# Spreading gamma and beta by TensorE, and low-rank factors without their zero rows, in an eight-core sequence block

### What is the reference?

```python
h = x @ W_in.T + b_in                       # per token, 1024 wide
s = s * decay + B_p * h_t;  y_t = C_p * s   # scan over the tokens
out = y @ W_out.T + b_out
x = layernorm(x + layernorm(out) * gamma + beta)
Wq = clip(round(W / scale), -128, 127) * scale,  scale = max|W| / 127
h = gelu(x @ Wq_fc.T + b_fc + 2 * (x @ A_fc.T) @ B_fc.T)      # 4096 wide, rank 16
x = layernorm(x + h @ Wq_proj.T + b_proj + 2 * (h @ A_proj.T) @ B_proj.T)
```

### What was edited?

`bet` and `gam` are no longer loaded by two broadcasts of 512 KB. They come in three rows `bgb` with the output bias, are split into three bf16 parts that sum to the float32 value, as the bias was already, and two matmuls each with a 0/1 matrix `sel` spread them over the partitions; ScalarE copies them out of PSUM. The factors `bfc4` and `bpj4` are loaded as 2 x 16 rows instead of 128, `afc4` likewise, into buffers cleared on GpSimd. The small constants are issued before the first weights. The second copies of gamma and beta (`gbc2`, `bbc2`, for the later blocks) are still broadcast. The rest of the diff moves waits into the functions that need them.

```diff
-    q.dma_start(out=lnr[0][p:p + 1, :], in_=bout).then_inc(d_bout, 16)
+    q.dma_start(out=lnr[0][p:p + 3, :], in_=bgb).then_inc(d_bout, 16)
-    q.dma_start(out=bbc[:], in_=bet.broadcast_to([128, D])).then_inc(d_gb, 16)
-    q.dma_start(out=gbc[:], in_=gam.broadcast_to([128, D])).then_inc(d_gb, 16)
-    q.dma_start(out=araw[:], in_=afc4).then_inc(d_la, 16)
+    for g in range(2):
+        rows = slice(32 * g, 32 * g + 16)
+        q.dma_start(out=araw[rows, :], in_=afc4[rows, :]).then_inc(d_la, 16)
...
+    load_sv()
+    load_bout()
+    load_ids()          # idb, sel (128x384 for 128x128), idf: were behind load_q(1)
     load_q(0)
     load_q(1)
...
-    g.dma_start(out=lb[:], in_=bfc4).then_inc(d_lb, 16)
+    def load_lb(w):
+        if w:
+            g.wait_ge(k_full, 32)
+        else:
+            g.wait_ge(c_lb, 1)
+        for k in range(2):
+            rows = slice(32 * k, 32 * k + 16)
+            g.dma_start(out=lb[rows, :], in_=(bpj4 if w else bfc4)[rows, :]).then_inc(d_lb, 16)
+    def clear_lb():     # ahead of the split of the bias
+        g.memset(lb[:], 0.0).then_inc(c_lb, 1)
...
+    def spread(i):      # TensorE, after 16 of the 40 groups of w_in
+        if i == 0:
+            t.wait_ge(c_bsp, 1)
+            t.wait_ge(d_idb, 48)
+        for h in range(2):
+            mm = t.matmul(pO[i][:, 512 * h:512 * h + 512], sel[:, 128 * i + 128:128 * i + 256],
+                          bsp[:, 512 * h:512 * h + 512], start=True, stop=True)
+        mm.then_inc(g_full, 1)
...
+    def keep_gb(i):     # ScalarE, after evac_u(15)
+        s.wait_ge(g_full, i + 1)
+        s.activation((gbc, bbc)[i][:], pO[i][:], AF.Identity).then_inc(g_free, 1)
```

More of the change, by code:

```diff
@@ L69, in build_nc @@
     cvec = dt("cvec", [128, 65], F32, "ExternalInput")
-    bout = dt("bout", [1, D], F32, "ExternalInput")
+    bgb = dt("bgb", [3, D], F32, "ExternalInput")
     gam = dt("gam", [1, D], F32, "ExternalInput")
@@ L75, in build_nc @@
     identb = dt("identb", [128, 128], BF16, "ExternalInput")
-    onesb = dt("onesb", [128, 128], BF16, "ExternalInput")
+    selb = dt("selb", [128, 384], BF16, "ExternalInput")
     yout = dt("yout", [TPC, D], F32, "ExternalOutput")
@@ L144, in build_nc @@
         idf = gat("idf", [128, 128], F32, wpj[3], 10240)
-        onb = gat("onb", [128, 128], BF16, wpj[3], 10752)
+        sel = gat("sel", [128, 384], BF16, wpj[3], 10752)
         ub = gat("ub", [128, 4, TT], BF16, la)
@@ L192, in build_nc @@
         c_bsp = sm("c_bsp")
+        c_lb = sm("c_lb")
+        g_full = sm("g_full")
+        g_free = sm("g_free")
         c_dec = sm("c_dec")
@@ L281, in _, with load_sv, load_bout @@
             def _(q):
-                q.dma_start(out=sv[:], in_=cvec).then_inc(d_const, 16)
-                q.wait_ge(c_nh, 2)
-                for p in (0, 32, 64):
-                    q.dma_start(out=lnr[0][p:p + 1, :], in_=bout).then_inc(d_bout, 16)
-                def load_q(n):
+                def load_sv():
+                    q.dma_start(out=sv[:], in_=cvec).then_inc(d_const, 16)
+                def load_bout():
+                    q.wait_ge(c_nh, 2)
+                    for p in (0, 32, 64):
+                        q.dma_start(out=lnr[0][p:p + 3, :], in_=bgb).then_inc(d_bout, 16)
@@ new lines, in load_ids, with load_gb2 @@
+                def load_ids():
+                    q.dma_start(out=idb[:], in_=identb).then_inc(d_idb, 16)
+                    q.dma_start(out=sel[:], in_=selb).then_inc(d_idb, 16)
+                    q.dma_start(out=idf[:], in_=identf).then_inc(d_idb, 16)
+                def load_gb2():
+                    q.wait_ge(h_full, 2 * NFCH)
+                    q.dma_start(out=gbc2[:], in_=gam.broadcast_to([128, D])).then_inc(d_gb2, 16)
+                    q.dma_start(out=bbc2[:], in_=bet.broadcast_to([128, D])).then_inc(d_gb2, 16)
@@ new lines, in load_afc, with load_apj, load_oct2 @@
+                def load_afc():
+                    q.wait_ge(s_carry, WG)
+                    q.wait_ge(s_yc, 32)
+                    for g in range(2):
+                        rows = slice(32 * g, 32 * g + 16)
+                        q.dma_start(out=araw[rows, :], in_=afc4[rows, :]).then_inc(d_la, 16)
+                def load_apj():
+                    q.wait_ge(s_la, 2)
+                    q.dma_start(out=araw[:], in_=apj4).then_inc(d_la, 16)
+                def load_oct2():
+                    q.wait_ge(k_free, 32)
+                    q.wait_ge(d_p[2], 16)
+                    q.dma_start(out=rawp[2][:].rearrange("p c n -> p (c n)"), in_=wpjP[2]).then_inc(d_p[2], 16)
@@ new lines, in load_bpb @@
+                def load_bpb():
+                    q.wait_ge(f_full, fcg(1, 0))
+                    q.dma_start(out=bpb[:], in_=bpj.broadcast_to([128, D])).then_inc(d_bp, 16)
+                def load_q(n):
+                    if n == 0:
+                        q.wait_ge(d_win[4], 16)
+                        q.wait_ge(d_x[XSLOT[1]], 16)
+                    elif n == 2:
+                        q.wait_ge(f_full, 8)
+                    elif n == 3:
+                        q.wait_ge(f_full, 16)
+                    elif n == 4:
+                        q.wait_ge(f_full, 24)
+                    elif n > 5:
+                        q.wait_ge(f_full, WG)
@@ L297, in load_x @@
                         q.wait_ge(e_full, 8)
+                    elif b < 2:
+                        q.wait_ge(c_bsp, 1)
+                    if b in (8, 9):
+                        q.wait_ge(h_free, 2 * 26)
                     q.dma_start(out=xsl(b)[:], in_=xtok[b]).then_inc(d_xb[xs_no(b)], 16)
@@ L311, in load_o @@
                     q.wait_ge(d_os[j % 2], 16 * (j // 2 + 1))
+                    if b == NHALF:
+                        q.wait_ge(h_free, 2 * NFCH)
                     if b > NHALF:
@@ L335, in load_again @@
                     place, nth = AGAIN[i]
+                    if i in (12, 13, 14):
+                        q.wait_ge(l_add, NHALF)
+                    elif i == 15:
+                        q.wait_ge(l_xb, NHALF)
+                    elif i == 16:
+                        q.wait_ge(t_full, NHALF)
+                    elif i == 17:
+                        q.wait_ge(s_la, 4)
+                    elif i == 23:
+                        q.wait_ge(f_full, fcg(1, 0))
                     if nth:
@@ L345, in load_a @@
                 def load_a(b):
-                    if b in (2, 3):
+                    if b < 2:
+                        q.wait_ge(d_sp[b], 16 * 3)
+                        q.wait_ge(l_zb, NHALF)
+                    elif b in (2, 3):
                         q.wait_ge(h_free, 2 * (25 + b))
@@ L357, in store, with store_last @@
                     q.dma_start(out=yout[128 * b:128 * b + 128, :], in_=asl(b)[:]).then_inc(d_out[AS[b]], 16)
-                q.wait_ge(d_win[4], 16)
-                q.wait_ge(d_x[XSLOT[1]], 16)
+                def store_last():
+                    for h in range(2):
+                        q.wait_ge(e_out, NB + h)
+                        q.dma_start(out=yout[128 * NB - 128:128 * NB, 512 * h:512 * h + 512],
+                                    in_=asl(NB - 1)[:, 512 * h:512 * h + 512]).then_inc(d_out[1], 16)
+                load_sv()
+                load_bout()
+                load_ids()
                 load_q(0)
                 load_q(1)
[L364 to L367, removed]
                 load_q(2)
-                q.wait_ge(f_full, 16)
                 load_q(3)
-                q.wait_ge(c_bsp, 1)
                 load_x(0)
                 load_x(1)
-                q.dma_start(out=bbc[:], in_=bet.broadcast_to([128, D])).then_inc(d_gb, 16)
-                q.dma_start(out=gbc[:], in_=gam.broadcast_to([128, D])).then_inc(d_gb, 16)
                 load_q(5)
-                q.wait_ge(f_full, 24)
                 load_q(4)
-                q.wait_ge(f_full, WG)
                 load_q(6)
@@ L382, in _ @@
                 spill_o(8)
-                q.wait_ge(s_carry, WG)
-                q.wait_ge(s_yc, 32)
-                q.dma_start(out=araw[:], in_=afc4).then_inc(d_la, 16)
+                load_afc()
                 spill_o(9)
@@ L400, in _ @@
                 spill_o(14)
-                q.wait_ge(s_la, 2)
-                q.dma_start(out=araw[:], in_=apj4).then_inc(d_la, 16)
+                load_apj()
                 spill(3)
@@ L422, in _ @@
                 load_again(14)
-                q.wait_ge(l_xb, NHALF)
                 load_again(15)
-                q.wait_ge(t_full, NHALF)
                 load_again(16)
[L428 to L431, removed]
+                load_oct2()
+                for i in range(17, 23):
                     load_again(i)
[L433 to L437, removed]
                 load_a(0)
-                q.wait_ge(d_sp[1], 16 * 3)
                 load_a(1)
-                q.wait_ge(f_full, fcg(1, 0))
                 load_again(23)
```

(185 more changed lines are left out.)

7 lines of the change are left out of this document (removed).

### What did one profiled run look like?

How to read it: one execution, slowest core, us unless ns; L and a number is a source line. 1 busy time by engine, 2 the same in 40 slices (tenths; PEclk the granted TensorE clock), 3 DMA queues, 4 the chain that set the end, 5 groups by cost and what they waited for, 6 DMA issues and landing times.

```text
span 673.3 us, 8814 instructions; the slowest of 8 cores (668.7 to 673.3 us)
## 1 busy us (share of the span) xinstructions
PE 619.3 (92%) x2857; PEld 280.5 (42%) x2914; DVE 342.2 (51%) x365; ACT 283.9 (42%) x353; POOL 184.2 (27%) x225
## 2 busy tenths in 40 slices
PE   1899896889887998999999999999999999999995
PEld 0344342434333443444444444444444444444442
DVE  0649976986699997787663212243412222000232
ACT  1356652457798848932066610026650004441000
POOL 5314332444221000223342373234410233000130
PEclk9989997989899999999999999999999999999998
DMA  8999999766666889776634301224200211000111
GB/s 112 173 254 298 223 270 336 273 228 199 210 249 196 335 253 279 256 168 210 210 127 134 117 32 62 94 94 157 94 32 32 89 68 63 1 0 1 63 62 63
DMA packets 20498, 102.99 MB, mean 153 GB/s; under 512 B 2659, under 2 KB 2787, under 8 KB 17510
## 3 DMA queue, kind: packets, MB, share of 16 engines
q1 hardware_dynamic: 18582, 91.94, 40.2%
q0 software_dynamic: 1872, 10.49, 9.6%
HBM read 91.93 MB, written 20.97 MB: 168 GB/s over the span
## 4 chain that ended last, share of the span: by engine, by line
PE 74%; DVE 8%; issue 6%; DMA 4%; ACT 3%; POOL 2%; another core or an unknown queue 1%; DVEq 0%; POOLq 0%; ACTq 0%
PE pO L793 31%; PE pF L772 29%; PE pF L683 4%; DMA xr<-xTt 4%; PE pF L750 2%; PE pF L707 2%; DVE samax L1088 2%; PE pF L793 2%; DVE srb L1081 2%; ACT ub L910 2%; DVE wfc L1140 1%; PE pO L707 1%; PE pO L741 1%; PE pF L721 1%
## 5 line engine op out<-in xcount | busy, mean ns | idle before, releaser
L772 PE MATMUL pF<-ybuf,wfc 128*128 128x512 bf16 x1002 | 226.1, 380 | 1.2
L793 PE MATMUL pO<-wpj,G 128*128 128x512 bf16 x942 | 217.4, 379 | 2.1 <-DVE lnr L1205 1.2
L975 ACT ACTIVATE G<-pF,sv,sscal 128x512 bf16<-128x512 f32 x128 | 99.2, 775 | 200.4 <-PE pF L772 197.3
L772 PEld LDWEIGHTS pF<-ybuf,wfc 128*128 128x128 bf16 x1024 | 100.2, 98 | 120.3 <-issue 1.7
L793 PEld LDWEIGHTS pO<-wpj,G 128*128 128x128 bf16 x960 | 93.8, 98 | 113.8 <-issue 1.6
L1205 DVE SCALAR_TENSOR_TENSOR lnr<-pO,sscal,lnr 128x1024 f32<-128x1024 f32 x13 | 16.7, 1283 | 180.1 <-PE pO L793 171.0
L683 PE MATMUL pF<-xr,win 128*128 128x512 bf16 x314 | 74.4, 396 | 20.1 <-DMA xr<-xTt 16.8
L683 PEld LDWEIGHTS pF<-xr,win 128*128 128x128 bf16 x320 | 31.6, 101 | 62.3 <-issue 29.4
L599 POOL TENSOR_SCALAR lnr<-lnr,rs,nb 128x1024 f32<-128x1024 f32 x14 | 16.7, 1192 | 103.5 <-DMA lnr<-aspill 64.7
L1081 DVE TENSOR_TENSOR_SCAN srb<-decay,carry,ub 128x512 f32<-128x512 f32 x32 | 40.0, 1275 | 7.8 <-ACT ub L910 4.9
L910 ACT ACTIVATE ub<-pF,cbb,cb 128x512 bf16<-128x512 f32 x40 | 30.8, 769 | 30.7 <-PE pF L683 30.7
(11 more groups left out here) (104 smaller groups left out, 522.5 us busy)
## 6 DMA issues: line engine op xcount, KB each, us to landing
rawp<-wpjP SPq DMA_DIRECT2D x9, 2048.0 KB, 10.9
rawq<-wfcQ SPq DMA_DIRECT2D x8, 2048.0 KB, 30.5
rre<-wpjP SPq DMA_DIRECT2D x16, 512.0 KB, 17.2
lnr<-xtok SPq DMA_DIRECT2D x14, 512.0 KB, 4.6
aspill<-lnr SPq DMA_DIRECT2D x14, 512.0 KB, 3.6
lnr<-aspill SPq DMA_DIRECT2D x14, 512.0 KB, 3.3
yout<-lnr SPq DMA_DIRECT2D x13, 512.0 KB, 2.6
xr<-xTt POOLq DMA_DIRECT2D x5, 1024.0 KB, 18.8
```

Source lines behind the costliest of these rows:

```text
L772: mm = t.matmul(fb(n), qdst(q)[:, k, 128 * m:128 * m + 128], ybuf[tt][:, k, :], start=(k == 0), stop=(k == NCH - 1))
L793: return t.matmul(pR(b)[:, 512 * h:512 * h + 512], G[:, gslot(m), 128 * (b % 4):128 * (b % 4) + 128], pdst(m)[:, 512 * h:512 * h + 512], s ...
L975: s.activation(G[:, p, :], fb(n), AF.Gelu, bias=col(C_BFC, m), scale=sscal[:, 1:2]).then_inc(f_free, 1)
```

### How fast was the old version?

| what | value |
|---|---|
| time, median of 3 (lowest to highest) | 675.35 us (675.35 to 675.95) |
| span of the profiled execution, slowest core | 673.3 us (cores 668.7 to 673.3) |
| TensorE busy | 619.3 us, 92% |
| VectorE, ScalarE, GpSimd busy | 342.2, 283.9, 184.2 us |
| share of the DMA engines, 0 to 118 us | 0.8 to 1.0 in nearly every stretch |
| broadcast `bbc<-bet`, issue to landing | 44.0 us, issued at 52.6 us |
| broadcast `gbc<-gam`, issue to landing | 46.5 us, issued at 53.6 us |
| `lb<-bfc`, issue to landing | 38.1 us, issued at 57.3 us |
| waits of TensorE, 0 to 200 us | first tile 14.6, second tile 2.2, then see the rows |

### Faster or slower?

The kernel now needs 1.1% less time.

The changed kernel took 668.74 us (median; 675.35 us before). The ratio is 0.9887 with a 95% interval of 0.9861 to 0.9913. Run once more, beside other runs of before, it took 669.5 us, ratio 0.9901 (0.9884 to 0.9919). So 6 to 8 us are gone; 5.5 us were forecast. Executions in which one die was disturbed are left out of every ratio here.

The account below looks back on a forecast made before the run. VectorE's 10.15 us wait for the load of rawq[5], behind full DMA engines, was taken to set the end, with TensorE paying behind it. 675.35 - 5.7 + 0.2 = 669.85 us; predicted 669.8 us, range 665.5 to 673.3 us.

Parts of the forecast that it names:

- 1.44 MB less, 5.7 us: In front of rawq[5]: 3.9 us at 372 GB/s or 6.9 us at 210 GB/s; 5.7 us taken as the gain.
- The waits of TensorE shrink by as much: TensorE's waits of 5.27 us for ScalarE, 2.19 and 2.42 us at the first layernorms shrink as VectorE's chain starts earlier.
- Added: 0.2 us: Four matmuls (about 0.9 us), two ScalarE copies of 1.2 us, a GpSimd clear and small packets before the first tiles: 0.2 us.
- The strongest way to slower: Constants compete with first tiles, copies delay scans 2.4 us, other transfers fill freed DMA time: about 678 us; slower, chance 0.06.

### Why was the prediction right, and where its terms were off?

**The main cause.** VectorE waited 10.15 us for one quarter of W_fc, rawq[5], behind 1.44 MB that the change takes out of a full DMA stream: the broadcasts of gamma and beta, and the zero rows of one low-rank factor. With both put back into the changed kernel, and all else of the change left in, the time was that of before (ratio 0.9998, 0.9977 to 1.0019). With them out and timed beside the same runs it is 0.9901 (0.9887 the first time). Measured at the last four maxima of W_fc, VectorE's chain starts 5.9 us earlier (127.96 to 122.05 us); 3.6 us are lost again when the broadcasts alone come back, 2.3 us when the zero rows alone do, and 7.2 us when both do. TensorE behind it waits 4.4 us less before the first low-rank matmul. The rest of the gain at the end, up to 2.4 of 6.2 us by the estimate below, is less time at half clock.

**"1.44 MB less, 5.7 us."** Right in size, with some luck. The 5.7 us were a choice between 3.9 and 6.9 us, the prices at the two rates. Against the kernel before, the maxima gained 5.9 us; against the changed kernel with both parts put back the bytes were worth 7.2 us, and the other edits took about 1.3 us of that away again. So, as far as one execution of each kernel tells, two terms of opposite sign were each too small by over 1 us, and their errors nearly cancelled at this place. The split was off too. I priced both parts by bytes as written, 4.3 us for the broadcasts and 1.6 us for the zero rows; they measured 3.6 and 2.3 us with the other part left out (4.9 and 3.6 us with the other part left in). The factor is read as float32 and written as bf16, so 0.79 MB are read for 0.39 MB written. By bytes read the two parts (1.05 and 0.79 MB) would share 5.9 us as 3.4 and 2.5 us, which is nearer; with cores 2 to 5 us apart in the one execution of each kernel it is not settled. That a broadcast reads the same 4 KB row again and again made no difference: with 128 separate rows as the source the maxima stood at 125.57 us, with the broadcasts at 125.65 us.

**The rate.** The two stretches of before from which the price was taken moved 372 and 210 GB/s. In the slow one the casting loads of GpSimd's queue (float32 read, bf16 written) took 64% of the DMA engines' time; in the fast one SyncE's queue, with the plain loads of W_fc, took 99.7%. The fast rate is no accident of one kernel: after the change 341 and 361 GB/s were moved from 100 to 119 us at a DMA share of 1.00 and 0.94. The Trainium skill, "HBM Reference", section Specifications (TRN2), gives about 358 GB/s for a core when both cores of a pair stream; the traces agree with it in these stretches.

**"The waits of TensorE shrink by as much."** Nearly. TensorE's idle time from 100 us to its first low-rank matmul fell from 7.56 to 3.12 us (median of the cores), 4.4 us, and that matmul starts 4.8 us earlier (160.75 to 155.94 us) where VectorE gained 5.9 us. Of the three waits, the 5.27 us for ScalarE went altogether, the one at the first norm stayed (2.19 us before, 2.44 us after), and the 2.42 us at the third norm had another cause: it follows a clash of VectorE and GpSimd (last section), no other core of that kernel has it, and two cores of the changed kernel still have a wait of 1.82 us there. Counting it among the waits that the load causes was wrong. The missing 1.1 us can be seen in the clock. After the wait of 2.44 us at the first layernorm the next eight matmuls took 3.36 us; before, on seven of eight cores, they took 1.89 us, since the stretch at half clock (1.2 for 2.4 GHz) had come earlier, behind the 5.27 us wait, in time in which TensorE was going to wait for VectorE anyway. In the changed kernel it falls on the path and costs 1.5 us on the slowest core. From that norm's first matmul to the first low-rank one TensorE took 40.69 us on the core of the changed kernel that was not at half clock there, as on four cores of the kernel before; the others of the changed kernel took 42.0 to 44.0 us, the longest two with that wait of 1.82 us in it. The Trainium skill, "TensorE: Matmul & The Clock Gate", Part 1, gives 426.7 ns from start to start of two 512-column matmuls at 1.2 GHz and 215.7 ns at 2.4 GHz; the rows agree (seven such steps and the 0.38 us of one matmul make 3.37 and 1.89 us).

**The end against this stage.** The spans of the cores fell by 5.9 us (median 671.45 to 665.55 us), about 1 us more than the first low-rank matmul had gained. The prediction had no term for it, and in these two profiled executions it goes with the clock: from the first low-rank matmul to the end the cores of both kernels with 4 to 8 us at half clock took 508.1 to 510.1 us, those with 14 us or more took 510.5 to 511.7 us, and of the latter the kernel before had four and the changed one two. Why they are fewer is not shown.

**"Added: 0.2 us."** Too small, though hidden by the other term. With both parts put back the maxima still come 1.3 us later than before. The four spreading matmuls took 0.38 us each in a stretch of 1.03 us and the two copies 2.03 us, but that kernel has neither of them. Its delay is there much earlier: the load of the first quarter of W_fc, which waits for the first tile and weights, was issued at 34.2 us (33.2 to 34.7 over the cores) for 32.9 us before (32.5 to 33.5), and at 33.7 us in the changed kernel. What has changed ahead of that load is the small constants, issued first, and the bias loads of three rows; which of these it is was not separated. The end shows no such cost: the time with both parts put back is that of before.

**The strongest way to slower** (the freed DMA time is filled by other transfers) did not come about in the changed kernel, but it is real. When the kernel before only had its broadcasts moved behind rawq[5], the maxima came 3.5 us earlier and the time fell by about 1 us (674.67 us): the bytes then stood in front of a store of W_out's result, for which ScalarE waited 8.25 us. The prediction argued only with what stands in front of rawq[5]. It came out right because the change removes the bytes instead of moving them, and so serves the transfers behind as well.

**More than the sum of its parts.** With the broadcasts alone removed the kernel gains 0.40%, with the zero rows alone 0.15%, with both 0.99 to 1.13%. At the maxima the gains over the kernel before do add up (3.6 and 2.3 us for 5.9 us); at the end they do not. A part of the difference is the half clock at the first norm: the eight matmuls behind it took 3.2 us (broadcasts in, zero rows out) and 3.45 us (the other way round) as medians in the two kernels that have one part removed, and 3.3 us in the changed one (2.7 us when it was run once more), so each pays about 1.4 us once, and the sum of the two gains pays it twice. That accounts for some 1.4 us of the 3 us or more between 0.55% and the whole.

The clock of whole executions points the same way. One minus a core's mean granted clock, times its span, is an estimate of what the half clock took (too high where TensorE waited anyway). Averaged over the cores of all executions that the ratio uses it was 7.0 us in the changed kernel and 9.4 us in the kernel before beside it: 2.4 us of the 6.2 us by which the mean span of a core fell there. With only one part removed next to nothing of this came, 7.9 us (zero rows out) and 8.1 us (broadcasts out) for 8.3 us of before beside them. The prediction named matmuls at half clock behind the waits but gave them no term. This overlaps with the 1.4 us above; the rest stays open.

### What carries over to other kernels?

In a stretch where the DMA engines are full, price a transfer at the consumer that waits behind it. Here the larger of its read and written bytes came nearer to what was paid, which is a hint and no proof; a broadcast into 128 partitions cost as much as a full load of that size. Look also at whether a shorter wait keeps TensorE at full clock, and where its half-clock stretch falls. Take bytes out rather than reorder them: moved behind the transfer that is waited for, they hold up the next one that someone needs, here a store that frees a buffer. And a vector that is spread over the partitions, or rows of zeros that fill up a tile, are bytes that an engine with slack can make on the chip.

### What did the runs show of the hardware that was not expected?

The same short operation on VectorE, scaling a factor out of `araw`, took 1.5 us on most cores and 3.5 to 3.7 us on others, in kernels before and after. In the kernel before, on core 0, VectorE and GpSimd side by side:

```profile
141.53 3.70 DVE L1122 TENSOR_SCALAR la<-araw,sscal 32x1024 bf16<-32x1024 f32 x2 [0.24 <-DVE sscal L1112]
142.34 2.35 POOL L564 TENSOR_TENSOR lnr<-lnr,bbc 128x1024 f32<-128x1024 f32 x1 [2.03 <-DMA lnr<-xtok]
```

The first row is two scalings of 0.74 us each when undisturbed, the second an addition of two tiles on GpSimd, whose start hangs on when a block of x lands. On core 0 the add began 0.81 us after the first scaling, just at the second, and that one took 2.93 us. On core 1 of the same kernel the add began at 146.10 us, long after, and the pair took 1.52 us. Over the 64 cores of the eight traces the pair was long on 13, and on these 13 and no other the add began 0.1 to 0.8 us after the first scaling. On seven more it began 0.9 to 1.2 us after it, when the second scaling was already running; there the pair kept its 1.5 us, and the add took 2.5 to 2.9 us for its usual 2.36 us. So whichever comes second seems to wait. The norm behind a long pair comes late: that is TensorE's 2.42 us wait at 146.70 us in the kernel before, which no other core of that kernel has. In the changed kernel cores 3 and 4 met it, with a wait of 1.82 us each.
